# Layer 1 of an interaction network: fp32 products as the stationary operand in place of split products as the moving one

**Trace summary.** The page is one execution under the profiler, slowest core; times in us unless marked ns, Lnnn a source line. Parts: engine busy times, 40 slices in busy tenths (PEclk is TensorE's granted clock), DMA queues, the critical chain, the costliest instruction groups (busy, mean ns, idle before and its releaser), DMA issues.

```text
span 327.5 us, 3528 instructions
## 1 busy us (share of the span) xinstructions
PE 244.4 (75%) x1234; PEld 191.8 (59%) x1234; DVE 182.1 (56%) x233; ACT 153.3 (47%) x230; POOL 180.3 (55%) x160
## 2 busy tenths in 40 slices
PE   0899002269794086979993988999588979999997
PEld 0397002146372074748883865788477748888796
DVE  0768000279959036595773587594736795686200
ACT  1300031135657234563757465664845763656512
POOL 5777777778888777787888778888100000000000
PEclk9999655758967569677996999599969987999999
DMA  6911010376730016774200367630006663000000
GB/s 190 393 22 9 6 8 6 78 229 218 235 88 7 6 18 208 224 221 122 63 6 7 92 212 232 223 91 8 2 11 217 221 224 128 22 0 0 2 0 2
DMA packets 22082, 33.17 MB, mean 101 GB/s; under 512 B 5626, under 2 KB 8250, under 8 KB 21938
## 3 DMA queue, kind: packets, MB, share of 16 engines
q1 hardware_dynamic: 17074, 31.67, 28.7%
q0 software_dynamic: 4992, 1.29, 4.6%
HBM read 6.10 MB, written 0.00 MB: 19 GB/s over the span
## 4 chain that ended last, share of the span: by engine, by line
PE 41%; POOL 26%; issue 13%; ACT 9%; DVE 6%; DMA 4%; SPq 1%; ACTq 0%
POOL emb L289 26%; PE bank L628 9%; PE bank L618 6%; PE bank L592 5%; PE bank L593 5%; PE bank L596 5%; PE bank L580 3%; ACT z_sb L348 3%; ACT ext L309 2%; DVE right L458 2%; PE bank L602 2%; PE bank L645 2%; PE bank L610 2%; DMA left<-turned 1%; ACT prod_hi L333 1%
## 5 line engine op out<-in xcount | busy, mean ns | idle before, releaser
L289 POOL DMA_INDIRECT emb<-in_tbl,ids x156 | 180.1, 1154 | 50.0 <-issue 47.2
L333 ACT CAST prod_hi<-right 117x1024 fp32r<-117x1024 f32 x48 | 50.5, 1052 | 50.0 <-DVE right L458 40.8
L471 DVE TENSOR_TENSOR prod_lo<-right,prod_hi 117x1024 fp32r<-117x1024 f32 x48 | 58.4, 1216 | 6.7 <-ACT prod_hi L333 6.7
L592 PE MATMUL bank<-prod_hi,wr 117*128 117x512 f32 (+1 forms) x112 | 55.2, 493 | 7.2 <-ACT prod_hi L331 7.2
L458 DVE TENSOR_TENSOR right<-right,bank 117x1024 f32<-117x1024 f32 x48 | 57.8, 1210 | 2.7 <-DMA right<-turned 2.7
L618 PE MATMUL bank<-diag,x_sb 128*128 128x320 f32 x128 | 43.9, 460 | 13.4 <-ACT z_sb L348 13.3
L593 PE MATMUL bank<-prod_hi,wr 117*128 117x512 f32 (+1 forms) x112 | 48.8, 436 | 0.0
L580 PE MATMUL bank<-ident,ext 128*123 128x128 f32 x64 | 14.8, 426 | 44.8 <-ACT ext L311 44.8
L596 PE MATMUL bank<-prod_lo,wr 117*128 117x512 f32 (+1 forms) x112 | 41.6, 444 | 2.9 <-DVE prod_lo L468 1.5
L348 ACT COPY z_sb<-bank 128x320 f32<-128x320 f32 x64 | 41.2, 753 | 1.6 <-PE bank L618 1.6
L580 PEld LDWEIGHTS bank<-ident,ext 128*123 128x123 f32 x64 | 13.9, 326 | 46.2 <-issue 46.2
(11 more groups left out here) (61 smaller groups left out, 200.2 us busy)
## 6 DMA issues: line engine op xcount, KB each, us to landing
right<-turned SPq DMA_DIRECT2D x96, 234.0 KB
left<-turned SPq DMA_DIRECT2D x48, 78.0 KB
emb<-in_tbl,ids POOLq DMA_INDIRECT x156, 2.4
w<-in_w SPq DMA_DIRECT2D x1, 2496.0 KB, 9.0
wt<-in_wt SPq DMA_DIRECT2D x2, 512.0 KB, 10.3
right<-in_w SPq DMA_DIRECT2D x1, 448.0 KB, 3.4
right<-in_w_mirror SPq DMA_DIRECT2D x1, 448.0 KB, 4.2
ids<-in_ids SPq DMA_DIRECT2D x1, 78.0 KB, 2.2
```

The source lines that it names most:

```text
L289: nc.gpsimd.indirect_dma_start(out=emb[:, t % NE, f * D:(f + 1) * D], out_offset=None, in_=A[f"tbl_{f}"], in_offset=bass.IndirectOffsetOnA ...
L333: nc.scalar.copy(prod_hi[c % NH][0:R], right[right_index(c) % NR][0:R]).then_inc(s_hi, 1)
L471: nc.vector.tensor_tensor(prod_lo[c % NH][0:R], right[right_index(c) % NR][0:R], prod_hi[c % NH][0:R].bitcast(F32), ALU.subtract).then_inc ...
L592: nc.tensor.matmul(x, wr[0:r, k, 1, :], hi[0:r, n, :], start=(k == 0), stop=False)
```

**Timings so far.**

- time, median of 3 runs: 328.23 us (326.04 to 329.48)
- the profiled execution: its own time, its span: 329.7 us, 327.5 us
- TensorE busy, mean granted clock: 244.4 us (75%), 0.844
- VectorE, ScalarE, GpSimd busy: 182.1, 153.3, 180.3 us
- `prod_hi` on ScalarE, 48 chunks of two row tiles: 50.5 us, 1052 ns each
- `prod_lo` on VectorE, the same chunks: 58.4 us, 1216 ns each
- the products on VectorE, the same chunks: 57.8 us, 1210 ns each
- weight loads of layer 2 on TensorE, 312: 39.1 us, 198 ns each
- TensorE waits for `ext`, 4 times: 44.8 us, longest 23.2 us
- gathers on GpSimd, 156: 180.1 us, 1154 ns each

**Task.**

```python
# X0 = Xi = e; for W in (W0 of 39*39 x 128, W1 of 39*128 x 128):
z = jnp.einsum('bmd,bnd->bdmn', X0, Xi)
z = z.reshape(z.shape[0], z.shape[1], M0 * mi)
Xi = jnp.einsum('bdp,po->bod', z, W)
res.append(Xi)
# z = sum over d of both results, 256 numbers a sample
h = jnp.concatenate([z, dense_ctx], axis=1)
h = jnp.maximum(h @ W_top1 + b_top1, 0.0)
h = jnp.maximum(h @ W_top2 + b_top2, 0.0)
y = h @ W_top3
```

**Patch.** The products stay fp32 and become the stationary operand, 128 columns at a time, and the weights, fp32 and in one part, the moving one. The result comes out with the (sample, d) pairs in the partitions, so that the copy `x1t_sb` and the turn `turn_x1` are gone. `prod_hi` and `prod_lo` are gone too, and `right` has 9 buffers instead of 6. The turn of `e` moves to the last chunk of its own group, and `spread`, `take_z` and `interact` move to other chunks.

```diff
-NR = 6
-NH = 3
+NR = 9
-        wr = sb("wr", [R, KT, 2, O], F32R)
+        wr = sb("wr", [R, KT, O])
 # SyncE, load_right
-                    sp.wait_ge(s_lo, right_chunk(rc - NR) + 1)
+                    sp.wait_ge(s_l1, right_chunk(rc - NR) + 1)
 # ScalarE
-            def split_hi(c): ...
-            def take_x1t(q): ...
             def take_x1(q):
-                act.wait_ge(s_xt, q + 1)
+                act.wait_ge(s_l1, (q + 1) * CHUNKS)
...
-                    split_hi(c + 2)
                     if q > 0:
                         if i == 0:
-                            take_x1t(q - 1)
-                        if i == 1:
                             take_x1(q - 1)
-                    if i == 1 and q < GS - 1:
-                        take_left(q + 1)
-                    if q > 0:
-                        if i == 3:
-                            take_z(q - 1, 0)
-                            take_z(q - 1, 1)
-                    if q > 1 and i == 0:
-                        take_z(q - 2, 2)
-                        take_z(q - 2, 3)
                     if i == 0 and turns_first(q):
                         extend(q // GROUPS + 1)
                         take_turned_a(q // GROUPS + 1)
+                    if i == 1 and q < GS - 1:
+                        take_left(q + 1)
+                    if q > 0 and 1 <= i < 3:
+                        take_z(q - 1, 2 * i - 2)
+                        take_z(q - 1, 2 * i - 1)
 # VectorE
-            def split_lo(c): ...
                     c = q * CHUNKS + i
-                    late = turns_first(q) and i > 0
-                    if not late:
-                        multiply(c + 3)
-                    split_lo(c + 2)
+                    if q > 0 and i == 0:
+                        for j in range(SUB):
+                            spread(q - 1, j)
                     if i == 0 and turns_first(q):
                         take_turned_d(q // GROUPS + 1)
-                    if q > 0 and i < 2:
-                        spread(q - 1, 2 * i)
-                        spread(q - 1, 2 * i + 1)
                     if i == 2 and mlp_tile(q) is not None:
                         add_ctx(mlp_tile(q))
-                    if late:
-                        multiply(c + 3)
+                    multiply(c + 3)
 # TensorE, layer1
-                for n, k in enumerate(tiles_of(i)):
-                    nc.tensor.matmul(x, wr[0:r, k, 1, :], hi[0:r, n, :], start=(k == 0), stop=False)
-                    nc.tensor.matmul(x, wr[0:r, k, 0, :], hi[0:r, n, :], start=False, stop=False)
-                pe.wait_ge(s_lo, c + 1)
-                for n, k in enumerate(tiles_of(i)):
-                    last = nc.tensor.matmul(x, wr[0:r, k, 0, :], lo[0:r, n, :], start=False, stop=(k == KT - 1))
+                pe.wait_ge(s_prod, c + 1)
+                for n, k in enumerate(tiles_of(i)):
+                    prod = right[right_index(c) % NR][0:r, n, :] if i else prod0[q % 2][:, :]
+                    for j in range(SUB):
+                        last = nc.tensor.matmul(x[:, j * O:(j + 1) * O], prod[:, j * P:(j + 1) * P], wr[0:r, k, :],
+                                                start=(k == 0 and j == 0), stop=(k == KT - 1 and j == SUB - 1))
                 last.then_inc(s_l1, 1)
-            def turn_x1(q): ...
 # TensorE, the loop
-                    if q > 0 and i == 0:
-                        turn_e(q - 1)
                     layer1(c)
-                    if q > 0:
-                        if i == 1:
-                            turn_x1(q - 1)
-                        if i >= 2:
-                            interact(q - 1, 2 * i - 4)
-                            interact(q - 1, 2 * i - 3)
+                    if q > 0 and 1 <= i < 3:
+                        interact(q - 1, 2 * i - 2)
+                        interact(q - 1, 2 * i - 1)
+                    if i == 3:
+                        turn_e(q)
```

More of the change, by code:

```diff
@@ L90, in turn_entries @@
     tile = [[("tile", t, b) for b in range(4)] for t in range(TILES)]
-    group = [[("e", q, 0)] + [("z", q, j) for j in range(SUB)] for q in range(GS)]
+    e = [[("e", q, 0)] for q in range(GS)]
+    z = [[("z", q, j) for j in range(SUB)] for q in range(GS)]
     out = tile[0]
     for q in range(GS):
-        out = out + (tile[q // GROUPS + 1] if turns_first(q) else []) + (group[q - 1] if q else [])
-    return out + group[GS - 1]
+        out = out + (tile[q // GROUPS + 1] if turns_first(q) else []) + (z[q - 1] if q else []) + e[q]
+    return out + z[GS - 1]
 def field(m):
@@ L137, in cin_tower @@
         right = [right_all[:, 2 * p:2 * p + 2, :] for p in range(NR)]
[L138 to L142, removed]
         x1_sb = [sb(f"x1_sb{p}", [P, SUB, O]) for p in range(2)]
@@ L155, in cin_tower @@
         spare = right_all[:, :, :].rearrange("p a b -> p (a b)")
-        spare_hi = prod_hi_all[:, :, :].rearrange("p a b -> p (a b)")
-        spare_lo = prod_lo_all[:, :, :].rearrange("p a b -> p (a b)")
         w0 = spare[:, 0:KT * O]
         w0_mirror = spare[:, KT * O:2 * KT * O]
-        w0_parts = spare_hi[:, 0:2 * KT * O].rearrange("p (k h o) -> p k h o", h=2, o=O)
-        place = [spare_lo[:, p * STEP * R:(p + 1) * STEP * R] for p in range(3)]
+        w0_parts = sb("w0_parts", [P, KT, 2, O], F32R)
+        place_all = sb("place", [P, 3, STEP * R], F32R)
+        place = [place_all[:, p, :] for p in range(3)]
         bank = [ctx.enter_context(nc.psum_tensor(f"bank{n}", [P, 512], F32)) for n in range(8)]
@@ L209, in cin_tower @@
         s_prod = sem("s_prod")
-        s_hi = sem("s_hi")
-        s_lo = sem("s_lo")
         s_l1 = sem("s_l1")
-        s_x1t = sem("s_x1t")
-        s_xt = sem("s_xt")
         s_x1 = sem("s_x1")
@@ L322, in take_left, with take_x1 @@
                 nc.scalar.copy(ps_left[q % 2][0:R, :], left[q % NL][0:R, :]).then_inc(s_left_ps, 1)
[L324 to L335, removed]
+            def take_x1(q):
                 act.wait_ge(s_l1, (q + 1) * CHUNKS)
-                nc.scalar.copy(x1t_sb[q % 2][:, :], x_bank(q)[:, :]).then_inc(s_x1t, 1)
-            def take_x1(q):
-                act.wait_ge(s_xt, q + 1)
                 nc.scalar.copy(x1_sb[q % 2][:, :, :],
@@ L379, in _ @@
             act.wait_ge(s_placed, 2 * KT)
-            for k in range(0, KT, 2):
-                r = ROWS0 if k == 0 else R
-                nc.scalar.copy(wr[0:r, k, :, :], ps_place[k][0:r, 0:2 * O].rearrange("p (h o) -> p h o", h=2)).then_inc(s_wr_a, 1)
+            for k in range(KT):
+                r = R if k else ROWS0
+                nc.scalar.copy(wr[0:r, k, :], ps_place[k][0:r, 0:O]).then_inc(s_wr_a, 1)
             extend(0)
@@ L385, in _ @@
             take_left(0)
-            for c in range(2):
-                split_hi(c)
             act.wait_ge(s_wt, 16 * 4)
@@ L420, in _ @@
                         take_y(mlp_tile(q - 1))
-            take_x1t(GS - 1)
-            for j in (2, 3):
-                take_z(GS - 2, j)
+            take_x1(GS - 1)
             take_y(TILES - 2)
-            take_x1(GS - 1)
             for j in range(SUB):
@@ L452, in multiply @@
                     dve.wait_ge(s_left_ps, q + 1)
+                    if q >= 2:
+                        dve.wait_ge(s_l1, (q - 2) * CHUNKS + 1)
                     nc.vector.tensor_tensor(prod0[q % 2][:, :], turned[t % 2][0:ROWS0, g, :], ps_left[q % 2][0:ROWS0, :],
@@ L460, in multiply @@
                                         ALU.mult).then_inc(s_prod, 1)
[L462 to L472, removed]
             def spread(q, j):
@@ L530, in _ @@
             dve.wait_ge(s_placed, 2 * KT)
-            for k in range(1, KT, 2):
-                nc.vector.tensor_copy(wr[:, k, :, :],
-                                      ps_place[k][0:R, 0:2 * O].rearrange("p (h o) -> p h o", h=2)).then_inc(s_wr_d, 1)
+            for k in range(KT):
+                r = R if k else ROWS0
+                dve.wait_ge(s_wr_a, k + 1)
+                nc.vector.tensor_tensor(wr[0:r, k, :], wr[0:r, k, :], ps_place[k][0:r, O:2 * O], ALU.add).then_inc(s_wr_d, 1)
             take_turned_d(0)
             dve.wait_ge(s_from_ctx, M1)
[L536 to L539, removed]
+            for c in range(3):
+                multiply(c)
             for q in range(GS):
@@ L584, in layer1 @@
                 q, i = divmod(c, CHUNKS)
-                x = x_bank(q)[:, :]
+                x = x_bank(q)
                 r = R if i else ROWS0
@@ L588, in layer1 @@
                     pe.wait_ge(s_x1, q - 1)
-                hi, lo = prod_hi[c % NH], prod_lo[c % NH]
-                pe.wait_ge(s_hi, c + 1)
+                pe.wait_ge(s_prod, c + 1)
                 for n, k in enumerate(tiles_of(i)):
-                    nc.tensor.matmul(x, wr[0:r, k, 1, :], hi[0:r, n, :], start=(k == 0), stop=False)
-                    nc.tensor.matmul(x, wr[0:r, k, 0, :], hi[0:r, n, :], start=False, stop=False)
-                pe.wait_ge(s_lo, c + 1)
-                for n, k in enumerate(tiles_of(i)):
```

(12 more changed lines are left out.)

**After the run.** The kernel after takes 303.58 us (302.35 to 304.69, 4 runs) where the kernel before took 327.48 us beside it: a ratio of 0.927, 95% interval 0.920 to 0.933. The profiled execution spans 301.5 us.

The account below looks back on a forecast made before the run. Gathers bound the kernel up to the first turn, then TensorE sets the pace. First turn near 114 us and 188 us from there make 302 us, plus 2 us for waits not seen: 304 us, range 296 to 315.

Parts of the forecast that it names:

- The gathers end a few microseconds earlier, the first turn at 114 us, 2 us gained: GpSimd's gathers, slowest where VectorE is busiest, should end a few microseconds earlier, so TensorE's first turn starts near 114 us.
- From the first turn to the end 188 us, and 2 us for waits not seen: TensorE after its first turn: tiles of 51 and 55 us, then 82 us; 188 us instead of 212, plus 2 us for waits.
- the last stretch: TensorE from the third turn to the end: 82 us forecast.
- the 0.2 to 0.6 us a group in the forecast: Layer 1 on TensorE: 56 instructions instead of 21 add 0.2 to 0.6 us a group.
- The 56 instructions of a group's layer 1 take 5.9 us, at worst 6.3, and their weight loads hide behind them: New layer 1 on TensorE: 28 fp32 products, 56 instructions, 5.9 us a group judged by layer 2's products, at worst 6.3.
- the fear: Layer 1's weight loads, 0.2 us each, no longer hide behind products of 0.1 us: 11 us a group, kernel about 360 us.
- TensorE's 2.04 us wait for a copy by ScalarE and the low clock behind it go; 3.5 of the 5 us before each turn stay: TensorE's 2.04 us wait and the 0.75 clock go; about 3.5 of 5 us before each turn stay, copy into ext unchanged.
- The chain product, split, subtract, matmul shrinks to product, matmul: Layer 1's chain loses the splits, 1.05 us a chunk on ScalarE and 1.22 us on VectorE.
- If the gathers stay as slow, 315 us: Slow case: GpSimd's gathers stay as slow as now, tile 3 is late and the kernel takes 315 us.

**Why the prediction of the time was right and its sum half wrong.**

304 us were forecast and 303.6 measured. So close a hit is luck, since two misses of opposite sign nearly cancel in it: TensorE's first turn, the transposition of the second batch tile with which its steady work begins, came 10 us earlier than forecast, and the rest took 7 us longer. (The measured time also stands some 2 us above the span from which the stretches are read.)

**The main cause of the gain is the removal of VectorE's subtraction that formed the low part of the products**, an operation with both operands in SBUF. With that operation alone taken out of the old kernel (the third product then reads the high part) it took 301.8 us, as fast as the changed kernel at 303.6. With an operation of that kind and size put back into the changed kernel, unused, it took 329.3 us, as slow as the kernel before at 328.3; with the same extra operation reading one operand from PSUM it took 303.4. In the changed kernel the whole cost of the subtraction goes through GpSimd's gathers, which it holds up. In the old kernel 8 us of it do, and the other 18 through VectorE's own program, in which it delays the products. The fp32 form of layer 1 is what allows the subtraction to go; by itself it gains nothing that these runs can tell from zero.

*The gathers end a few microseconds earlier, the first turn at 114 us, 2 us gained: far too little.* The turn came at 104.15 instead of 115.78 us, 11.6 us. The prediction had put the slow gathers down to how busy VectorE was and spread the relief accordingly. The load is not the cause: with the subtraction's operand moved from SBUF to PSUM and VectorE as busy as before, the mean gather fell from 1154 to 947 ns and the old kernel from 328.3 to 320.1 us. The step that failed is the relief of the gathers: 2 us came from how busy VectorE was, with no regard to which single operation a gather meets. In the kernel before, 121 of the 156 gathers took less than 1 us and 35 took 1.08 to 2.47, and GpSimd's and VectorE's timelines side by side name the operation: each of the 37 gathers that began while a subtraction was running ended 0.8 to 0.9 us after it.

The Trainium skill states the conflict in "SBUF — State Buffer", section "Who interferes with whom": a VectorE instruction with two SBUF inputs contends with a GpSimd instruction that reads SBUF, one with at most one SBUF input (outside the faster modes) does not. The traces agree for these gathers, whose indices lie in SBUF: 1.96 us beside the one kind, 0.96 beside the other. The same section reports that a probe did not see an elementwise operation on two tensors stall a DMA, and infers that descriptors need only the other interface; for indirect gathers the runs show otherwise, and they decide.

*From the first turn to the end 188 us, and 2 us for waits not seen: too little by 7.* It took 197.4 us, against 211.7 before, so TensorE's part gained 14.3 us where 22 were forecast. Tiles of 52.8 and 57.0 us stood against 51 and 55, the last stretch, from the last turn to the end, 87.6 against 82. The groups were nearly right: 8.98 us against 8.8 for one without layer 2. Missed was the wait for the activation in front of the second of the last layers, 1.2 us for each of three tiles, which was no term of the sum. Most of all the last stretch was missed: 6.7 us less than the 88.7 before were forecast, and it came to 1.1 us less. The new layer 1 costs TensorE more than the 0.2 to 0.6 us a group in the forecast. In the last group but one, where TensorE neither waits nor slows down in either kernel, the same work took 12.74 us before and takes 13.66: layer 1 some 0.7 us more, and the parts of layer 2 between its chunks, now 1.34 us each and 1.26 before, the rest. Where there are few waits to remove, that takes the gain back; the old kernel without the subtraction needed 83.0 us for this stretch. The whole stretch and this group, before and then after (length, busy by engine, clock):

```profile
238.79:327.50 88.71, 82.96 (x489) 68.87 (x489) 46.12 (x61) 44.42 (x76) 0.00 (x0) 0.94 0.24 76
282.11:294.85 12.74, 12.74 (x81) 10.94 (x80) 8.43 (x12) 6.53 (x10) 0.00 (x0) 1.00 0.00 0
```

```profile
213.90:301.50 87.60, 82.79 (x636) 75.46 (x636) 28.34 (x41) 26.53 (x53) 0.00 (x0) 0.98 0.24 78
253.88:267.54 13.66, 13.66 (x112) 12.86 (x111) 4.96 (x7) 3.12 (x5) 0.00 (x0) 1.00 0.01 1
```

*The 56 instructions of a group's layer 1 take 5.9 us, at worst 6.3, and their weight loads hide behind them:* 0.112 us each for those of 117 rows, 16 in 1.79 us, so some 6.3 us, the upper end. The rows of layer 2 were the right model, and the loads of 0.2 us did not slow the products, which was the fear.

*TensorE's 2.04 us wait for a copy by ScalarE and the low clock behind it go; 3.5 of the 5 us before each turn stay:* the wait went, the group that ran at a granted clock of 0.75 ran at 1.00, and 3.1 us stayed before the later turns. Which of the moves and missing copies removed the wait was not tried one by one; without the subtraction the old kernel still had 9.4 us of such waits, 13.3 before.

*The chain product, split, subtract, matmul shrinks to product, matmul:* it did, but the link from the subtraction to the matmul was not where it hurt. When, with the subtraction reading PSUM, TensorE no longer waited for it but VectorE still did it, the old kernel took 320.9 us, like the 320.1 with the wait. The subtraction delayed the products behind it in VectorE's program, and ScalarE's split, with the copies behind it, waited for those: 40.8 us before, 40.4 us with the link cut, 26.2 us without the subtraction.

*If the gathers stay as slow, 315 us:* that price was too small. In the changed kernel with slow gathers put back (1203 ns on average, 1154 before) it is 329 us, because a tile's 39 gathers then take 60 to 63 us and TensorE, with 57 us of its own, waits at every turn (11.7 us at the second). Before, gathers and TensorE ran at nearly the same pace, 57 to 60 and 61 to 62 us a tile. So relief of the gathers alone was worth 8 us in the old kernel, and in the new one 26.

The move of the turn of `e` into its own group is no source of the gain that the ratio shows: with it undone the ratio to the kernel before was 0.927, as with it (the medians, 306.5 and 303.6 us, leave room for a little). What the larger `right` ring does by itself was not tried.

**What to carry to other kernels.**

Where two engines share no data and like instructions of one of them differ in length, lay their timelines side by side before the load of either is called the cause. Here the memory of one operand decided, and with that operand in PSUM the same VectorE work no longer held up GpSimd. Where two paces are nearly equal, a gather's and a compute engine's, price a change against both, since the second one takes back what the first gives. And a total that comes out right proves no term: check each stretch of the sum against the trace.

**What the runs showed of the hardware.**

An indirect gather of GpSimd takes 0.94 us by itself. In the kernel before, 37 gathers began while a VectorE subtraction with two SBUF operands was running, and each ended 0.81 to 0.87 us after the subtraction: a gather that began 0.07 us into one of 1.22 us took 1.96 us. Where the subtraction began during the gather, some were held up (2.47 us) and some were not (0.94 us); the runs do not show what decides. Beside an operation of the same length with one operand in PSUM a gather stays at 0.94 to 0.96. The output type made no difference (rounded in the kernel before, plain fp32 in the extra operation).

An fp32 product with 128 moving columns is two instructions 0.112 us apart at a granted clock of 1.00, 0.224 us together. A product of 512 columns in the rounded type took 0.23 us in the trace before, from start to start:

```profile
223.75 0.39 PE L593 MATMUL bank<-prod_hi,wr 117*128 117x512 f32 x1
223.98 0.40 PE L592 MATMUL bank<-prod_hi,wr 117*128 117x512 f32 x1
```

So the fp32 product takes about four times as long a column. The Trainium skill, "FP8 and Floating Point Precision", section "TensorE Precision Notes", gives four passes for true fp32; the two rows agree.
